# Making ternary weight tiles beside the attention instead of ahead of it

## The edit

The second stage is gone. The ternary tile has one buffer, and its making is cut into pieces that VectorE does in the slots of the attention, two tiles a head; a transposing transfer from SBUF to SBUF turns it in place of TensorE, ScalarE and DRAM. All 64 F products are now jobs of the slots of the attention, eight a head; none is made ahead of it. Wq has one buffer in place of two. The cosine and sine tables come in blocks of 512 columns, each loaded before it is used. The blocks of Wo are kept in two parts, block 1 is loaded in head 4 and block 0 in head 7, and ScalarE starts the loads of the attention output of heads 0 to 6 in the last seven slots. K and V are laid out so that a key/value head no longer used can be overwritten.

```diff
@@ -95,52 +94,74 @@
 _job(("CM",), "v")
 for _tb in range(3):
     _job(("QP", 0, _tb), "v")
-for _k in range(4 * EARLY):
-    _job(("F", _k // 4, _k % 4), "v")
 N_A = len(JOBS)
...
 
     if s >= NU:
         return None
     h, qt, g, j = unit(s)
-    if j < 2 and (g == 0 or h < H - 1):
-        return ("Q", h, 3, j) if g == 0 else ("Q", h + 1, g - 1, j)
-    if h < H - 1:
-        if g >= 1 and j >= 2:
-            k = 6 * h + 2 * (g - 1) + j - 2
-            return ("F", EARLY + k // 4, k % 4)
-    elif 4 <= qt <= 9:
-        k = 6 * h + qt - 4
-        return ("F", EARLY + k // 4, k % 4)
-    return None
-
-
-def end_job(s):
+    if qt < 2:
+        return ("Q", h, 3, qt)
+    if h == H - 1:
+        k = qt - 2 if qt < 6 else qt - 3 if 7 <= qt < 11 else None
+    elif g == 0:
+        k = j - 2
+    elif j < 2:
+        k = 2 * g + j
+    else:
+        return ("Q", h + 1, g - 1, j - 2)
+    return None if k is None else ("F", 2 * h + k // 4, k % 4)
+
+
+def rope_at(s):
 
     if s >= NU:
         return None
     h, qt, g, j = unit(s)
-    if j == 3:
-        if g == 0:
-            return ("QP", h, 3)
-        if h < H - 1:
-            return ("QP", h + 1, g - 1)
+    if qt == 2:
+        return (h, 3)
+    if j == 0 and g >= 2 and h < H - 1:
+        return (h + 1, g - 2)
+    if qt == 0 and h >= 1:
+        return (h, 2)
     return None
 
 
-def rope_at(s):
+def end_job(s):
+
+    pair = rope_at(s - 1) if s >= 1 else None
+    return ("QP",) + pair if pair else None
+
+
+def tern_step(s):
 
     if s >= NU:
         return None
-    h, qt, g, j = unit(s)
-    if j == 2:
-        if g == 0:
-            return (h, 3)
-        if h < H - 1:
-            return (h + 1, g - 1)
+    h, qt, _, _ = unit(s)
+    if 1 <= qt <= 5:
+        return 2 * h + 1, qt - 2
+    if 8 <= qt <= 12 and h < H - 1:
+        return 2 * h + 2, qt - 9
     return None
+
+
+def tern_load(s):
+
+    if s >= NU or unit(s)[0] == H - 1:
+        return None
+    h, qt, _, _ = unit(s)
+    return 2 * h + 2 if qt == 6 else 2 * h + 3 if qt == 13 else None
+
+
+def tern_turn(s):
+
+    if s >= NU:
+        return None
+    h, qt, _, _ = unit(s)
+    return 2 * h + 1 if qt == 6 else 2 * h + 2 if qt == 14 and h < H - 1 else None
 
...
@@ -254,11 +275,11 @@
         xnT = new("xnT", 4 * NCH * 512, BF16)
         kT = new("kT", 4 * T, BF16)
         vt = new("vt", NT * 512, BF16)
-        wq = [new(f"wq{k}", NCH * 256, BF16) for k in range(2)]
+        wq = new("wq", NCH * 256, BF16)
+        wf = new("wf", C, F32)
         qT = new("qT", 2 * T, BF16)
-        qf = [new(f"qf{k}", C, BF16) for k in range(2)]
-        cosT = new("cosT_sb", T, BF16)
-        sinT = new("sinT_sb", T, BF16)
...
-        wo = [over("wo0", NCH * 512, BF16, "wq0"), over("wo1", NCH * 512, BF16, "kT"),
-              over("wo2", NCH * 512, BF16, "vt"), over("wo3", NCH * 512, BF16, "pt")]
+        wo = [[over("wo0a", 4096, BF16, "wq"), over("wo0b", 4096, BF16, "wf")],
+              [over("wo1a", 4096, BF16, "kT", 8192), over("wo1b", 4096, BF16, "vt")],
+              [over("wo2a", 4096, BF16, "kT"), over("wo2b", 4096, BF16, "vt", 8192)],
+              [over("wo3a", 4096, BF16, "pt"), over("wo3b", 4096, BF16, "pt", 8192)]]
         NYB = 10
         yb = [over(f"yb{k}", 512, F32, "es0", 2048 * k) for k in range(NYB)]
...
@@ -377,13 +399,21 @@
         @block.sync
         def _(sp):
             for dst, src in ((ident, "ident"), (dirs, "dirs"), (maskS, "maskS"), (maskG, "maskG"),
-                             (hs, "HS"), (bias, "BIAS"), (cosT, "cosT"), (sinT, "sinT")):
+                             (hs, "HS"), (bias, "BIAS")):
                 sp.dma_start(out=dst[:], in_=ap[src][:]).then_inc(d_const, 16)
+
+            def load_cs(n):
+                if n >= 2:
+                    sp.wait_ge(v_rp, 4 * CS_LAST[n - 2] + 4)
+                sp.dma_start(out=cs[n % 2][:], in_=ap["CS"][CS_TB[n]]).then_inc(d_cs[n % 2], 16)
+
             for tt in range(NT):
                 if tt >= 3:
                     sp.wait_ge(a_norm, tt - 2)
                 sp.dma_start(out=xt[tt % 3][:], in_=ap["X"][tt * 128:(tt + 1) * 128, :]
                              ).then_inc(d_xt[tt % 3], 16)
+                if tt in (3, 4, 11, 15):
+                    load_cs((3, 4, 11, 15).index(tt))
 
             def load_xT(k):
                 _, o, tb = F_LIST[k]
@@ -393,39 +423,23 @@
...
-            nx = NT - 1
-            for k in range(2):
-                load_xT(nx)
-                nx += 1
-
-            def load_qf(o):
-
-                sp.wait_ge(p_job, JOB[("F", o - 2 if o >= EARLY + 2 else o - EARLY, 3)] + 1)
-                sp.dma_start(out=qf[o % 2][:], in_=qf_dram[o]).then_inc(d_qf[o % 2], 16)
-
-            for k in range(2):
-                sp.wait_ge(d_qst[k], 16 * (NT - EARLY) // 2)
-            load_qf(EARLY)
-            load_qf(EARLY + 1)
+            def turn_tern(o):
+                sp.wait_ge(v_q, 5 * o + 5)
+                if o >= 1:
+                    sp.wait_ge(p_job, JOB[("F", o - 1, 3)] + 1)
+                sp.dma_start(out=qf[:].rearrange("p (c n) -> p c n", n=128), in_=tern[:],
+                             transpose=True).then_inc(d_qf, 16)
+
+
+            sp.wait_ge(p_turn, TURN[("x", NT - 1, 1)] + 1)
+            load_xT(0)
+            load_cs(4)
+            turn_tern(0)
+            sp.wait_ge(d_kp, 16)
+            sp.dma_start(out=kpb[0][:], in_=kp_dram[0].partition_broadcast(128)).then_inc(d_kpb[0], 16)
+            for n in (5, 6, 7):
+                load_cs(n)
+
             def turn_p(u):
...
+                if tern_turn(s):
+                    turn_tern(tern_turn(s))
+                if rope_at(s):
+                    if next_cs < len(CS_TB):
+                        load_cs(next_cs)
+                    next_cs += 1
                 if qt == 2 and h < H - 1:
                     if h >= 1:
                         sp.wait_ge(a_eg, NT * h)
...
-            sp.wait_ge(p_job, max(JOB[F_LIST[-1]], JOB[("Q", H - 1, 3, 1)]) + 1)
-            for h in range(H):
-                for k in range(2):
-                    sp.wait_ge(d_ao[k], 16 * 4 * (h + 1))
-                sp.dma_start(out=aoT[:, 2 * h * T:(2 * h + 2) * T].rearrange("p (c t) -> p c t", c=2),
-                             in_=ao_dram[2 * h:2 * h + 2].rearrange("c p t -> p c t")
-                             ).then_inc(d_aoT[h], 16)
+                if key and key[0] == "F" and F_NO[key] + 1 < len(F_LIST):
+                    load_xT(F_NO[key] + 1)
+            sp.wait_ge(d_ao[0], 16 * 4 * H)
+            sp.wait_ge(d_ao[1], 16 * 4 * H)
+            sp.dma_start(out=aoT[:, 2 * (H - 1) * T:].rearrange("p (c t) -> p c t", c=2),
+                         in_=ao_dram[2 * H - 2:2 * H].rearrange("c p t -> p c t")).then_inc(d_aoT[H - 1], 16)
             for k in range(3):
...
@@ -507,17 +534,11 @@
                 gp.dma_start(out=y_dram[o * 128:(o + 1) * 128, tb * 512:(tb + 1) * 512],
                              in_=xy[k % 3][:]).then_inc(d_y[k % 3], 16)
 
+            gp.wait_ge(a_norm, 9)
+            load_wf(0)
+            load_wf(1)
             copied(gp, JOB[("KP", 3)])
             gp.dma_start(out=kp_dram, in_=kprow[0:H, :]).then_inc(d_kp, 16)
-            for o in range(NT):
-                if o >= EARLY:
-                    turned(gp, TURN[("w", o, 1)])
-                    gp.dma_start(out=qf_dram[o], in_=qst[o % 2][:]).then_inc(d_qst[o % 2], 16)
-                if o >= 1:
-                    store_y(o - 1)
-            store_y(NT - 1)
-            gp.wait_ge(p_job, JOB[("F", EARLY - 1, 3)] + 1)
-            load_wq(1)
             for s in range(NSLOT):
                 if s >= 1 and main_job(s - 1) and main_job(s - 1)[0] == "F":
                     store_y(F_NO[main_job(s - 1)])
@@ -527,22 +548,27 @@
                         copied(gp, JOB[("OV", h, g, half)])
                         gp.dma_start(out=ao_dram[2 * h + half][:, g * 512:(g + 1) * 512],
                                      in_=ao[half][:]).then_inc(d_ao[half], 16)
-                if s < NU and s % NT == 2:
-                    h = s // NT
+                if s >= NU:
+                    continue
+                h, qt, _, _ = unit(s)
+                if qt == 2:
                     gp.wait_ge(p_job, JOB[("Q", h, 3, 1)] + 1)
-                    if h + 2 < H:
-                        load_wq(h + 2)
-                    if h == H - 1:
-                        for q in range(4):
-                            gp.dma_start(out=wo[0][:, q * 2048:(q + 1) * 2048].rearrange("p (c n) -> p c n", c=4),
-                                         in_=ap["WO"][q * 512:(q + 1) * 512, 0:512]
-                                         .rearrange("(c p) n -> p c n", p=128)).then_inc(d_wo[0], 16)
+                    if h + 1 < H:
+                        load_wq(h + 1)
+                if tern_load(s):
+                    load_wf(tern_load(s))
+                if h == 4 and qt == 8:
+
+                    gp.wait_ge(p_s, 4 * NT)
```

(156 more changed lines are left out.)

102 lines of the change are left out of this document (43 added, 59 removed).

## What the kernel has to compute

```python
xn = _layernorm(x)                                   # [T, C]
q, k, v = xn @ Wq, xn @ Wk, xn @ Wv                  # 8 / 2 / 2 heads
q, k = _apply_rope(q, cos, sin), _apply_rope(k, cos, sin)
scores = jnp.where(causal, einsum('bhtd,bhsd->bhts', q, k) * scale, NEG)
out = softmax(scores) @ v
geo = qp[..., :, None] * kp[..., None, :]            # from the first 3 columns of q and k
geo_out = softmax(jnp.where(causal, geo, NEG)) @ v
out = out + head_scales * (geo_out - out)            # attn = out @ Wo
threshold = 0.7 * jnp.mean(jnp.abs(w), axis=-1, keepdims=True)
qw = jnp.where(w > threshold, 1.0, jnp.where(w < -threshold, -1.0, 0.0))
x = x + out @ Wo + einsum('bsi,oi->bso', xn, qw) + bias
```

## Where the time went without the edit

| | before |
|---|---|
| time, median of 3 runs | 1381.61 us (1379.95 to 1407.55) |
| the profiled execution: its own time | 1377.89 us |
| its span, slowest core | 1376.4 us |
| spans of the 8 cores | 1356.3 to 1376.4 us |
| TensorE busy | 1116.6 us, 81% |
| VectorE busy | 752.7 us, 55% |
| ScalarE busy | 554.8 us, 40% |
| granted TensorE clock, slowest core | 0.932 |
| DMA | 193.32 MB, mean 140 GB/s |

### Its profile

How to read it: one execution, slowest core, us unless ns; L and a number is a source line. 1 busy time by engine, 2 the same in 40 slices (tenths; PEclk the granted TensorE clock), 3 DMA queues, 4 the chain that set the end, 5 groups by cost and what they waited for, 6 DMA issues and landing times.

```text
span 1376.4 us, 18866 instructions; the slowest of 8 cores (1356.3 to 1376.4 us)
## 1 busy us (share of the span) xinstructions
PE 1116.6 (81%) x5565; PEld 530.0 (39%) x5672; DVE 752.7 (55%) x1653; ACT 554.8 (40%) x1014; POOL 159.1 (12%) x265
## 2 busy tenths in 40 slices
PE   0877887666699798898898888989987478599997
PEld 0433434333244344343444443434443233244443
DVE  2555427555467778487687686786865701112121
ACT  1433323444356555465574655556744600000000
POOL 2000000111200110100101001000011021111111
PEclk9989988988899999899999999999998889799999
DMA  9932112778965644746665656553549499965653
GB/s 198 244 113 85 39 47 93 229 236 254 170 106 131 121 108 116 128 97 139 101 122 117 124 127 130 113 124 97 121 94 170 80 251 205 241 198 140 156 147 105
DMA packets 217347, 193.32 MB, mean 140 GB/s; under 512 B 151320, under 2 KB 180120, under 8 KB 213152
## 3 DMA queue, kind: packets, MB, share of 16 engines
q1 hardware_dynamic: 172608, 122.86, 38.6%
q0 software_dynamic: 44640, 69.26, 22.2%
HBM read 129.12 MB, written 48.27 MB: 129 GB/s over the span
## 4 chain that ended last, share of the span: by engine, by line
PE 50%; DMA 18%; DVE 13%; issue 11%; ACT 6%; SPq 0%; DVEq 0%; POOL 0%; ACTq 0%; POOLq 0%
PE ps_j L595 7%; PE ps_s L725 6%; PE ps_j L701 5%; PE ps_t L595 5%; PE ps_t L701 5%; PE ps_s L595 4%; ACT es L1067 4%; PE ps_s L686 3%; DMA ptb<-es 3%; PE ps_s L687 3%; PE ps_j L725 3%; DMA OUTT<-yb 3%; PE ps_t L725 3%; DMA wf<-WF 3%; DVE nmx L923 3%
## 5 line engine op out<-in xcount | busy, mean ns | idle before, releaser
L923 DVE TENSOR_REDUCE nmx<-ps_s 128x1 f32<-128x128 f32 (+15 forms) x128 | 165.1, 1290 | 146.0 <-PE ps_s L689 145.8
L1067 ACT ACTIVATE es<-ps_s,nmx 128x128 bf16<-128x128 f32 (+15 forms) x128 | 148.8, 1162 | 146.3 <-DVE nmx L923 111.5
L1055 ACT ACTIVATE eg<-kpb,nmg,qp 128x128 bf16<-128x128 bf16 (+14 forms) x120 | 149.0, 1242 | 104.3 <-DVE es L943 103.5
L686 PE MATMUL ps_s<-kT,qT 128*128 128x512 bf16 (+3 forms) x314 | 110.6, 352 | 41.5 <-ACT es L1067 39.8
L725 PE MATMUL ps_s<-aoT,wo 128*128 128x512 bf16 x503 | 117.7, 389 | 24.0 <-DVE yb L952 21.4
L595 PE MATMUL ps_j<-xnT,wq 128*128 128x512 bf16 x470 | 109.2, 385 | 7.9 <-DMA wq<-WQ 7.4
L595 PE MATMUL ps_j<-xnT,qf 128*128 128x512 bf16 x452 | 111.7, 401 | 0.9 <-issue 0.4
L687 PE MATMUL ps_s<-kT,qT 128*128 128x512 bf16 (+3 forms) x315 | 107.1, 352 | 2.7 <-ACT es L1067 2.5
L595 PE MATMUL ps_t<-xnT,wq 128*128 128x512 bf16 x468 | 107.4, 379 | 0.6
L952 DVE TENSOR_TENSOR yb<-ps_s,yb 128x512 f32<-128x512 f32 x32 | 20.3, 686 | 148.0 <-PE ps_s L725 74.7
L943 DVE TENSOR_TENSOR es<-es,eg 128x128 bf16<-128x128 bf16 (+15 forms) x128 | 92.9, 726 | 14.4 <-DVE es L941 1.4
(11 more groups left out here) (129 smaller groups left out, 1629.7 us busy)
## 6 DMA issues: line engine op xcount, KB each, us to landing
xt<-X SPq DMA_DIRECT2D x16, 1024.0 KB, 9.5
wf<-WF SPq DMA_DIRECT2D x16, 1024.0 KB, 8.7
xy<-XT SPq DMA_DIRECT2D x64, 256.0 KB, 4.3
y_dram<-xy POOLq DMA_DIRECT2D x64, 256.0 KB, 3.3
yb<-y_dram SPq DMA_DIRECT2D x64, 256.0 KB, 5.7
OUTT<-yb POOLq DMA_DIRECT2D x64, 256.0 KB, 4.9
wq<-WQ POOLq DMA_DIRECT2D x32, 256.0 KB, 8.3
ao_dram<-ao POOLq DMA_DIRECT2D x64, 128.0 KB, 2.9
```

Of the source, the lines that this page charges most:

```text
L686: pe.matmul(o, q0, kT[:, k0:k0 + w], start=True, stop=False)
L923: ve.reduce_max(nmx[s % 2][:], ps_s[:, b0:b0 + (s % NT + 1) * 128], AX.X, negate=True).then_inc(v_mx, 1)
L1055: ac.activation(e[:, 0:kl - 128], kpb[h % 2][:, 0:kl - 128], AF.Exp, bias=nmg[:, s:s + 1], scale=qp[:, s:s + 1], accum_out=sm[:, 2:3])
L1067: ac.activation(es[s % 3][:, 0:kl], ps_s[:, b0:b0 + kl], AF.Exp, bias=nmx[s % 2][:], accum_out=sm[:, 0:1]).then_inc(a_es, 1)
```

## Forecast, written ahead of the run

It took TensorE as nearly full in the attention (126 of 140 us), with VectorE delaying the reduction the exponent waits for. Sum: 1382 - 120 + 40 + 15 - 30 = 1287 us, range 1255 to 1322.

## Measured

New time over old: 0.9627, so faster.

| | before | after |
|---|---|---|
| time, median of 4 runs | 1380.81 us | 1332.68 us (1328.9 to 1335.77) |
| ratio | | 0.9627, 95% interval 0.9589 to 0.9665 |
| span of the profiled execution, slowest core | 1376.4 us | 1328.8 us |
| granted TensorE clock, that core | 0.932 | 0.938 |

What follows compares the result with a forecast made beforehand.

Steps and rivals of the forecast that it cites:

- The stage taken out: Before the attention: removing the ternary stage of 129 us, with attention starting once head 0 has its broadcast row, gives -120 us.
- head 0's broadcast row: Ahead of the attention: attention can begin once head 0 has this row, put at 9 us.
- The attention: From first to last maximum of the scores: moved products +40 us and VectorE's ternary work +15 us, forecast +55 us.
- the price of the 16 moved products: In the attention: 16 jobs of 16 matmuls take 55 us on TensorE, 15 of them filling idle time, so +40 us.
- a quarter of VectorE's 58 us for the ternary tiles: In a head's middle slots: VectorE's work delays the reduction the exponent waits for; with denser transfers, +15 us.
- The strongest way that I had named to the other side: Attention: single buffers and turning transfers stop TensorE twice a head (96 us), VectorE costs its full 58: 1426 us; slower, chance 0.02.
- The output stage: After the attention: TensorE's stop and low clock of 0.66 go, and attention output fetches after the last product go: -30 us.
- the second block of output weights: Output stage: TensorE stands 16 of 20 us until this block is there; the stop goes, part of the -30 us.
- fetching heads 0 to 6 of the attention output earlier is a gain: Output stage: these heads are no longer fetched after the last product, part of the -30 us.

## Looking back

### Why the prediction was wrong

It forecast the right way and 1287 us (1255 to 1322); measured were 1332.7 us. The main cause of what was measured: the separate ternary stage went, and the first maximum of the scores came at 246.3 in place of 358.1 us, 111.8 us earlier; the attention gave 75.9 us back and the output stage gained 11.8 us. Of the 46 us between forecast and measurement 8 arose ahead of the attention, 21 in it and 18 behind it.

The stage taken out, forecast -120 us, came to -111.8 us: right, 8 us too much. I gave 9 us to head 0's broadcast row. In the chain of the kernel after, from 222.8 us:

```profile
222.80 10.60 DMA kp_dram<-kprow
...
233.89 4.76 DMA cs<-CS
...
245.75 0.27 PE ps_s L699
```

The store of that row took 10.6 us, and a block of the cosine and sine tables, which SyncE fetches behind the row, 4.76 us more; the rope and the scores waited for it.

The attention, forecast +55 us, came to +75.9 us, and both terms of it failed. The step that failed most is the price of the 16 moved products, 40 us, worked out from the share of idle time. They cost next to nothing in this kernel: with 52 us of their matmuls left out it took 1339.1 us in place of 1332.7, and with a fourth buffer for the x blocks that they are added to 1329.3 us in place of 1324.7. I had read idle time as a share of the attention (14 of 140 us) and let 15 of 55 us fall into it. But the idle time is not spread: a head (16 slots, one for each query tile) waits in its slots 4 to 6 for turned probabilities, and this wait ends when the transfer ends, not when TensorE has less to do. In head 3 that transfer landed at 580.0 us with the full products and at 580.4 us without them. The loads of Q weights beside it, 256 KB each, set that end: with those of six heads left out, the same cut of matmuls brought 34.3 us (1319.2 to 1284.9 us).

The second term was a quarter of VectorE's 58 us for the ternary tiles, 15 us. Cutting its compares and subtracts to 32 of 1024 columns took 48 us of work off VectorE and brought 21 us. That is the smaller part of the error. What I left out altogether is larger: the ropes were moved to slots 0, 8 and 12, where VectorE is what the next exponent waits for. Slots 0 and 8 took 1.3 and 1.9 us more than before, slot 12 2.0 us more even without the compares, and slot 10, where a rope had been, 1.3 us less: about 3.8 us a head, some 27 us for seven heads. Taken over all slots but 2 to 6, with the compares cut, it is 3.1 us a head, 22 us. (Slot 6 had a rope too, but there the transfer set the time.) This is read from slot times and from the chain; no run put the ropes back, so that the ropes are the cause is not shown. ScalarE's sum of absolute values, which also stands in slot 8, is not it: cut to 64 of 2048 columns it brought 5.6 us, inside the scatter, and slot 8 did not move.

Two more costs of the attention were in no term. The load of output weight block 1 in head 4 made a turning transfer take 18.2 us; with the load in four parts over two heads, head 4 took 102.5 in place of 113.2 us (109 to 110 us in four other runs that kept it whole). And the fetch of an x block waits for a store to y_dram that lies behind the Q weight loads; a fourth buffer for x took 8 us off the median, near the limit of what the intervals separate (ratios of 0.9573 and 0.9627).

These costs, 21, 22 to 27, 7 to 11 and 8 us, come to 58 to 67 of the 75.9 us. Of the rest only this can be said: head 6, which now loads Q weights where before it loaded none, grew by 16.1 us (by 8 to 11 in four of the other runs), heads 0 to 3 and 5 by 4 to 8; no run left out that load alone. That the forecast of the attention came within 21 us is luck: 40 us of it were not there, and most of what was there had no term.

The strongest way that I had named to the other side, two stops of TensorE in each head through the single buffers (96 us), was not seen: the turned ternary tile was waited for 8.5 us in the whole attention.

The output stage, forecast -30 us, came to -11.8 us. The stop and the low clock did go: from the first output product to the end it took 231.8 in place of 256.7 us. But what ended the stop had been misread. It was to be the second block of output weights; its four transfers, begun from 1120.4 us on, had landed by about 1163 us, and TensorE stood from 1184 to 1200 us. Chain of the kernel before:

```profile
1149.11 41.27 DMA OUTT<-yb
...
1190.44 8.09 DMA yb<-y_dram
...
1199.33 0.70 DVE yb L952
...
1200.17 4.95 PE ps_s L725 x15
```

TensorE waited for VectorE's additions, behind which it may overwrite the sums that it has made; they waited for a block of y, and the fetch of that block for a store of the output, which took 41.27 us. Twelve weight transfers of 512 KB ran beside that store, a median of 47.8 us to landing; after the change eight were left, and the first such store in the chain took 19.85 us. No run tested how much of the store's time was due to them.

The other step that failed here is that fetching heads 0 to 6 of the attention output earlier is a gain. These fetches (1 MB each) run beside the last turning transfers, which took 19.7 us in place of 4.4 us, and the time from the last maximum to the first output product grew from 23.6 to 36.7 us. With the fetches put behind the last turning transfer it fell to 25.7 us, but from the first output product to the end it then took 13.8 us more, 12 of them in the first 16 output blocks, and the kernel took 1328.0 us, not to be told from 1332.7.

The Trainium skill, page "DMA: Bandwidth & Descriptors", section "Issuing engines are not separate DMA queues", says that transfers begun by different engines run on the same 16 DMA engines and interleave. By that rule turning transfers of SyncE can slow down beside fetches of ScalarE and loads of GpSimd; the trace agrees, with 19.7 us beside the first and 18.2 us beside the second, where the median over the kernel after was 4.3 us.

### What to carry to other kernels

Idle time belongs to the wait that ends it. Before a job is priced against a share of idle time, ask in its own stretch what ends the wait: if it is a transfer, work put into the wait can be free and leaving it out can bring nothing; if it is the engine whose work was moved in, even one busy 75% of the time, its pieces count there. When large loads are brought forward, look at what short transfers run beside them on which the next product waits, and spread the loads over the slots; and when a change moves several things, price the small ones that it moves along too.

### What the runs showed that I had not expected

Leaving out 52 us of matmuls made the kernel no faster, with three buffers and with four (1339.1 and 1329.3 us). In both the granted clock was also lower, 0.902 to 0.924 and 0.916 to 0.927 by core, against 0.936 to 0.944 in the changed kernel, 0.922 to 0.948 with four buffers and full products, and 0.934 to 0.940 once the Q weight loads were gone too. TensorE there waits longer for turned probabilities: 46.3 and 50.3 us in place of 16.5 and 2.6 us. The low clock is part of why the cut kernel lost: in head 3 the work just after the wait took 6.23 us at 0.75 of the full clock in place of 4.70 us at 1.00, with four buffers. The missing gain is not due to it, since the transfer that ends the wait landed no earlier. How much of the whole time it makes was not measured.

Turning transfers took longer beside others: the same kind took 4.3 us as a median over the kernel after, 8.9 us beside four casting loads, 18 to 20 us beside four loads or three fetches of 0.5 to 1 MB. A ternary tile of 512 KB took 6.0 us at best, 7.4 us as a median, so 71 GB/s. The Trainium skill, page "Advanced Engine Details and Errata", section "X-Bar Transpose (TRN2)", holds turning transfers to be as fast as ordinary ones, at 350 to 400 GB/s; no turning transfer that was read here came near that, and the measurement decides.
